# Position sums in two products, half-height gathers, and a new order around them in an attention and expert kernel

## What was changed

The bias is kept as two parts of which the first holds two of the three bfloat16 pieces, one in the upper and one in the lower 64 partitions; `eye` becomes two 64 x 64 identities above and beside each other, so that one product of 128 rows adds two pieces, and a second one of 64 rows adds the third. The gather makes 64 rows where it made the same rows twice. The values of a tile are made with both halves of the heads on their own 64 partitions, in eight smaller products where there were two, and ScalarE copies them with two instructions where it used four. In TensorE's slot the values stand behind the transposes of the weighted values, and four of the six position products behind the weighing, the last two behind the output projection. TensorE's slots 4 to 13 are a loop over registers where they were written out. The sync engine's load of `w1` part `first` of expert `i`, and what ScalarE and GpSimd do with it, come one slot pair later.

```diff
@@ constants and buffers
+PLACE = (0, 2, 1)
-        bias = sb("bias", [P, PART, NH, L], bf16)
+        bias = sb("bias", [P, 2, NH, L], bf16)
-        LOOP_A = 2
+        LOOP_A, LOOP_B = 2, 7
@@ sync engine
-            sp.wait_ge(s_lo, EARLY.index(("rest", 4)) + 1)
-            load_first(0)
-
             def slot_(i, r):
                 load_x(Tile(i, r + 3))
                 if r == 0 and (not isinstance(i, int) or DOWN0 + i < NCH):
                     if isinstance(i, int) and i == 0:
                         sp.wait_ge(s_lo, EARLY.index(("down", 2)) + 1)
-                    elif isinstance(i, int) and i >= E + 1:
-                        sp.wait_ge(s_lo, NEARLY + 2 * E + i - E)
+                    else:
+                        sp.wait_ge(s_lo, NEARLY + 2 * i - 1)
+                    load_down(DOWN0 + i, 0)
+                if r == 1 and (not isinstance(i, int) or i < E):
+                    if isinstance(i, int) and i == 0:
+                        sp.wait_ge(s_lo, EARLY.index(("rest", 4)) + 1)
                     else:
                         sp.wait_ge(s_lo, NEARLY + 2 * i)
-                    load_down(DOWN0 + i, 0)
-                if r == 1 and (not isinstance(i, int) or i + 1 < E):
-                    sp.wait_ge(s_lo, NEARLY + 2 * i + 1)
-                    load_first(i + 1)
+                    load_first(i)
@@ GpSimd, slot_
-                if r == 1 and (not isinstance(i, int) or 0 <= i < E):
-                    pool.wait_ge(s_hi, NEARLY + 2 * i + 1)
-                    first_lo(i)
+                if r == 1 and (not isinstance(i, int) or 1 <= i <= E):
+                    pool.wait_ge(s_hi, NEARLY + 2 * i)
+                    first_lo(i - 1)
@@ ScalarE, values and slot_
                 for h in range(2):
-                    for w in range(2):
-                        ins = act.activation(
-                            vbd[t.par][h * L:(h + 1) * L, w, :, h, 0:HD],
-                            bank[3][w * L:(w + 1) * L, 0:C].rearrange("p (j h d) -> p j h d", h=2, d=HD)[:, :, h, :], ACT.Copy)
+                    ins = act.activation(vbd[t.par][h * L:(h + 1) * L, :, :, h, 0:HD],
+                                         bank[3][h * L:(h + 1) * L, 0:C].rearrange("p (w j d) -> p w j d", w=2, d=HD), ACT.Copy)
-                if r == 0 and (not isinstance(i, int) or 0 <= i < E):
-                    act.wait_ge(s_raw1[0], 16 * E + 16 * (i + 1))
-                    act.activation(w1h[:, bass.ds(i, 1), :].rearrange("p a f -> p (a f)"), raw1[0][:, :],
+                if r == 0 and (not isinstance(i, int) or 1 <= i <= E):
+                    act.wait_ge(s_raw1[0], 16 * E + 16 * i)
+                    act.activation(w1h[:, bass.ds(i - 1, 1), :].rearrange("p a f -> p (a f)"), raw1[0][:, :],
                                    ACT.Copy).then_inc(s_hi, 1)
@@ VectorE, eye and bias_of
-            dve.tensor_copy(eye[:, :], ident)
+            dve.tensor_tensor(eye[:, :].rearrange("p (w l) -> p w l", w=2), ident[:, 0:L].unsqueeze(1).to_broadcast([P, 2, L]),
+                              ident[:, L:P].unsqueeze(1).to_broadcast([P, 2, L]), ALU.add)
-                dve.tensor_copy(bias[:, :, :, a:b], at[:, 0:(b - a) * PART * NH]
-                                .rearrange("p (m h t) -> p t h m", h=NH, t=PART)).then_inc(s_bias, 1)
+                parts = at[0:L, 0:(b - a) * PART * NH].rearrange("p (m h t) -> p t h m", h=NH, t=PART)
+                dve.tensor_copy(bias[0:L, :, :, a:b], parts[:, 0:2, :, :])
+                dve.tensor_copy(bias[L:P, 0, :, a:b], parts[:, 2, :, :]).then_inc(s_bias, 1)
@@ TensorE, gather
-                        for w in range(2):
-                            ins = mm(gathered(m)[w * L:(w + 1) * L, :], hot[k][:, m, :],
-                                     rel3[:, k, :, :].rearrange("p h t -> p (h t)"), start=k == 0, stop=k == 1)
+                        ins = mm(gathered(m)[0:L, :], hot[k][:, m, :],
+                                 rel3[:, k, :, :].rearrange("p h t -> p (h t)"), start=k == 0, stop=k == 1)
@@ TensorE, position
-                    for of in range(PART):
-                        mm(s_ps[:, j, :], eye[:, :],
-                           bias[:, of, :, :].rearrange("p (k j h) m -> p k j (h m)", k=2, j=PAIRS)[:, :, j, :],
-                           start=of == 0, stop=of == PART - 1)
+                    for of, rows in enumerate((P, L)):
+                        mm(s_ps[:, j, :], eye[0:rows, :],
+                           bias[0:rows, of, :, :].rearrange("p (k j h) m -> p k j (h m)", k=2, j=PAIRS)[:, :, j, :],
+                           start=of == 0, stop=of == 1)
@@ TensorE, values
-                for k in range(2):
-                    ins = mm(bank[3][:, 0:C], xnT[:, k, :], wv[:, k, :], start=k == 0, stop=k == 1)
+                for w in range(2):
+                    for k in range(2):
+                        for h in range(2):
+                            ins = mm(bank[3][h * L:(h + 1) * L, w * CH:(w + 1) * CH], xnT[:, k, w * L:(w + 1) * L],
+                                     wv[:, k, :].rearrange("p (j h d) -> p h j d", h=2, d=HD)[:, h, :, :],
+                                     start=k == 0, stop=k == 1)
@@ TensorE, slot_
                     project(soon)
-                if soon.there():
-                    values(soon)
                 if last.there():
                     weigh(last)
...
                 position(soon, range(2))
                 if last.there():
                     o_turn(last)
+                if soon.there():
+                    values(soon)
                 if old.there():
                     gate(old)
-                position(soon, range(2, PAIRS))
                 if last.there():
                     y_of(last)
+                position(soon, range(2, PAIRS))
                 if new.there():
                     xn_turn(new)
@@ TensorE, the slots
-            for s in range(0, LAST):
+            for s in range(0, 2 * LOOP_A):
+                slot_(s // 2, s % 2)
+            with pe.Fori(LOOP_A, LOOP_B) as i:
+                slot_(i, 0)
+                slot_(i, 1)
+            for s in range(2 * LOOP_B, LAST):
                 slot_(s // 2, s % 2)
```

More of the change, by code:

```diff
@@ L465, in slot_ @@
                 rstd_of(Tile(i, r + 2), v_mv, mv, veps, rstd, g_ve, g_rs, 1e-6)
-                if r == 1 and (not isinstance(i, int) or 0 <= i < E):
-                    pool.wait_ge(s_hi, NEARLY + 2 * i + 1)
-                    first_lo(i)
+                if r == 1 and (not isinstance(i, int) or 1 <= i <= E):
+                    pool.wait_ge(s_hi, NEARLY + 2 * i)
+                    first_lo(i - 1)
                 if r == 0 and (not isinstance(i, int) or 1 <= i and DOWN0 + i <= NCH):
-                    pool.wait_ge(s_hi, NEARLY + (2 * i if not isinstance(i, int) or i <= E else E + i))
+                    pool.wait_ge(s_hi, NEARLY + (2 * i - 1 if not isinstance(i, int) or i <= E + 1 else 2 * E + 2))
                     down_lo(DOWN0 - 1 + i, 0)
@@ L733, in rel_part @@
                 dve.wait_ge(s_rel, 2 * k - 1)
-                dve.tensor_tensor(relrest[k - 1][:, :, :], of[:, :, :], rel3[:, :, :, k - 1], ALU.subtract).then_inc(s_rel, 1)
+                dve.tensor_tensor(relrest[k - 1][:, :, :], of[:, :, :], rel3[:, :, :, PLACE[k - 1]], ALU.subtract).then_inc(s_rel, 1)
                 dve.wait_ge(s_rel, 2 * k)
-                dve.tensor_copy(rel3[:, :, :, k], relrest[k - 1][:, :, :]).then_inc(s_rel, 1)
+                dve.tensor_copy(rel3[:, :, :, PLACE[k]], relrest[k - 1][:, :, :]).then_inc(s_rel, 1)
             rel_part(1)
```

## What the kernel has to compute

```python
x = x + attention(layernorm(x))          # 8 images of 192 x 16 x 16, windows of 64 tokens, 12 heads of 16
    q, k, v = (proj(W) for W in (Wq, Wk, Wv))
    bias = rel_pos_bias[:, rel_coords]   # 12 x 64 x 64 out of a table of 12 x 225
    attn = einsum('bhwnld,bhwnmd->bhwnlm', q, k) / SCALE + bias
    p = softmax(attn)
    o = einsum('bhwnlm,bhwnmd->bhwnld', p, v)
    ... = einsum('bchw,oc->bohw', o, Wo) + b
t = tokens(x)
x = t + experts(layernorm(t))            # 6 experts, 192 -> 768 -> 192, top 2 by gate
```

## The kernel as it stood

| what | before |
| --- | --- |
| runs | 376.73, 379.49, 382.68 us |
| profiled execution: time, span | 381.44, 379.6 us |
| granted TensorE clock, mean over the span | 0.917 |
| PE, DVE, ACT, POOL busy | 86%, 61%, 48%, 41% |
| PE busy in 30 to 52 us, and granted clock | 14.76 of 22.00 us, 0.69 |
| PE busy in 72 to 162 us (nine stretches of 10 us) | 9.29 to 9.78 of 10 us, clock 1.00 |
| eight products with wq: in the slot at 52.63 us | 1.04 us |
| GpSimd's rstd of one tile (L429 and L431, 238 and 568 ns each) | 0.81 us |

### Profiler output for the unedited kernel

The page is one execution under the profiler, slowest core; times in us unless marked ns, Lnnn a source line. Parts: engine busy times, 40 slices in busy tenths (PEclk is TensorE's granted clock), DMA queues, the critical chain, the costliest instruction groups (busy, mean ns, idle before and its releaser), DMA issues.

```text
span 379.6 us, 10682 instructions
## 1 busy us (share of the span) xinstructions
PE 327.6 (86%) x3080; PEld 296.6 (78%) x3081; DVE 232.1 (61%) x842; ACT 181.1 (48%) x439; POOL 156.5 (41%) x201
## 2 busy tenths in 40 slices
PE   3995799999999999975189999999999999999235
PEld 2884688888888788763079999999999999999212
DVE  6945066777776677663546566666666665665155
ACT  1444357776666766641124444444545445444113
POOL 0737417555666664436202344333443333433400
PEclk9999589999999999975579999999999999999855
DMA  6715402222222211210110111111111111110095
GB/s 155 204 53 156 136 14 66 76 81 88 75 74 85 74 33 55 82 55 32 53 23 26 46 50 49 44 34 42 52 33 52 42 32 52 42 43 23 21 340 157
DMA packets 25269, 27.06 MB, mean 71 GB/s; under 512 B 3696, under 2 KB 22546, under 8 KB 25242
## 3 DMA queue, kind: packets, MB, share of 16 engines
q1 hardware_dynamic: 21498, 20.20, 18.3%
q0 software_dynamic: 3312, 6.33, 4.9%
q10 hardware_dynamic: 432, 0.15, 0.2%
HBM read 18.04 MB, written 9.08 MB: 71 GB/s over the span
## 4 chain that ended last, share of the span: by engine, by line
PE 77%; DVE 9%; DMA 4%; issue 3%; POOL 3%; ACT 1%; SPq 1%; DVEq 0%; ACTq 0%; POOLq 0%
PE bank L1032 35%; PE up_ps L1032 23%; PE up_ps L1270 6%; PE up_ps L1104 2%; PE up_ps L1096 2%; DMA w2s<-made 2%; DVE soft L1019 2%; PE bank L1154 2%; POOL w1e L439 1%; DVE osb L805 1%; PE bank L1096 1%; PE bank L1249 1%; PE bank L1250 1%; DVE inv L801 1%; PE bank L1059 1%
## 5 line engine op out<-in xcount | busy, mean ns | idle before, releaser
L512 POOL DMA_INDIRECT made<-row,dest x37 | 36.8, 994 | 97.8 <-DVE row L988 97.8
L1032 PE MATMUL bank<-w2s,split 128*128 x444 | 72.0, 311 | 1.4 <-DVE split L979 1.4
L1032 PEld LDWEIGHTS bank<-w2s,split 128*128 128x128 f32 x444 | 64.2, 189 | 1.7 <-issue 1.6
L979 DVE TENSOR_TENSOR split<-up_ps,split 128x384 fp32r<-128x384 f32 x74 | 37.8, 553 | 41.8 <-ACT split L673 41.8
L666 ACT ACTIVATE soft<-up_ps 128x768 f32<-128x768 f32 x37 | 30.0, 812 | 44.3 <-PE up_ps L1032 44.3
L1032 PE MATMUL up_ps<-w1h,split 128*128 x148 | 41.8, 364 | 1.5 <-DVE split L974 1.5
L462 POOL DMA_INDIRECT routed<-row,slot x32 | 32.9, 1027 | 12.6 <-issue 12.6
L673 ACT ACTIVATE split<-up_ps 128x384 fp32r<-128x384 f32 x74 | 32.3, 489 | 11.3 <-PE up_ps L1270 11.3
L429 POOL TENSOR_SCALAR veps<-mv 128x1 f32<-128x1 f32 x32 | 7.6, 238 | 69.0 <-DVE mv L861 44.7
L680 ACT ACTIVATE soft<-bank 128x192 f32<-128x192 f32 x37 | 12.3, 332 | 43.7 <-PE bank L1032 23.1
L1270 PE MATMUL up_ps<-cst,soft 128*128 128x128 f32 x222 | 30.3, 272 | 0.7 <-ACT soft L666 0.7
(11 more groups left out here) (171 smaller groups left out, 749.6 us busy)
## 6 DMA issues: line engine op xcount, KB each, us to landing
row<-routed SPq DMA_DIRECT2D x37, 97.0 KB
raw<-in_w SPq DMA_DIRECT2D x12, 288.0 KB, 3.2
w2s<-made SPq DMA_DIRECT2D x8, 384.0 KB, 7.6
raw<-in_w SPq DMA_DIRECT2D x12, 192.0 KB, 3.3
raw<-in_w SPq DMA_DIRECT2D x6, 384.0 KB, 2.8
xin<-in_x SPq DMA_DIRECT2D x16, 96.0 KB
out<-arena SPq DMA_DIRECT2D x4, 192.0 KB, 4.1
made<-row,dest POOLq DMA_INDIRECT x37, 2.3
```

The lines of the kernel that those rows point to most:

```text
L512: pool.indirect_dma_start(out=made[:, :], out_offset=bass.IndirectOffsetOnAxis(ap=dest[par][:, :], axis=0), in_=yrow[par][:, 0:C], in_offs ...
L979: dve.tensor_tensor(hTl[:, 3 * n:3 * n + 3, :], up_ps[:, 2 + n, 0:3 * P].rearrange("p (a b) -> p a b", a=3), hTh[:, 3 * n:3 * n + 3, :].bi ...
L1032: return pe.matmul(o, a, b_, start=start, stop=stop)
```

## Forecast, written ahead of the run

TensorE's issue order was taken to bound the attention stage, with a load ahead of it. From 379.5 us: start -9, gather -1, steady slots -1.5, loop +1.5, giving 369.5 us, range 362 to 377.

## Timing with the edit

Change in run time: +3.8%.

The changed kernel takes 398.34 us (median of ten runs, 391.92 to 404.43) where the kernel before takes 380.14 us (ten runs beside it): slower, the ratio is 1.0385, 95% interval 1.0334 to 1.0436. The ratio is that of the four runs that lay within 1.5% of the fastest (median 394.91 us, granted clock 0.909 to 0.922); the other six, and the profiled execution (span 399.2 us, granted clock 0.891), ran at a lower clock.

The account below looks back on a forecast made before the run.

Parts of the forecast that it names:

- the net of the steady slot: TensorE's repeating attention slot: fewer position sums against a longer wait before the turning, net -0.1 us a slot, -1.5 in all.
- The products of the positions: Position sums in TensorE's steady slot: three of nine go, saving about 0.35 us a slot.
- The start: Before the steady slots: tile 3's x no longer waits behind a weight load, its turn comes near 41, about 9 us gained.
- The idle 4.84 us: TensorE's idle time in the kernel before, waiting for the x of tile 3, which the change was to remove.
- The gather: The gather's products are halved, but the one-hots pace most of it: about 1 us gained.
- the values: Values in TensorE's slot, 16 half-width instructions for 4: 0.7 to 0.8 us as before if the two halves overlap.
- the loop: TensorE's new loop over slots: register waits give about 1.5 us back.
- The strongest way to no gain: Value halves don't overlap, costing 1.5 us; with loop register work each of 14 slots loses 0.7, leaving 379 us.

## Looking back

### Why the prediction was wrong

Forecast were 369.5 us, a gain; measured were 398.34 us, with a ratio of 1.0385 to the kernel before. **The main cause is the new order of TensorE's slot: it puts the values behind the turning (the transposes) of the weighted values and ahead of the gate, and the turning cannot come earlier in return.** With TensorE's order alone put back, the changed kernel took 380.43 us, ratio 0.9976; with the order alone taken into the kernel before, that one took 389.12 us, ratio 1.0201. So the order by itself shows about half of the loss; the other half came only where the new products stood in the new order. Putting the values back without the last position products left 390.06 us, ratio 1.021, so the place of those counts as well.

*The step that failed* is the net of the steady slot. The prediction took the values out of the stretch ahead of the turning, let the wait there grow "by about 0.2, since VectorE's chain is unchanged", and booked -0.1 us a slot. It took the turning to follow the weighing. In the trace of the kernel before, the turning stood 6.05 to 6.26 us behind TensorE's scores in every slot of tiles 3 to 14, and the reciprocal that leads to it began 0.4 to 0.6 us behind the end of GpSimd's second scatter. That was 0.55 to 0.70 us behind the weighing, which the reciprocal followed within 0.06 us in the slot of tile 2, which has no scatter. The scatters follow the count of the slot before, through VectorE and GpSimd, and not the weighing. So the 0.64 us by which the weighing came earlier became waiting (0.91 us instead of 0.26), and the 0.81 us of the values were added between the turning and the gate, from which VectorE's choice of experts and TensorE's count of the choices lead to the next scores: the count came 3.07 us behind the turning instead of 2.07. With the second position product made over 128 rows, the four products ahead of the turning took 0.31 us less and the wait 0.31 us more, 1.82 us together as in the change. With GpSimd's scatters moved to the end of its slot the kernel took 383.63 us, ratio 1.0058, with the values still behind the turning.

*The clock* was not in the sum for the slots at all. In the trace of the change two slots without a fall take 9.51 and 9.24 us, about 1 us more than the 8.4 before; over the 12 slots from 55.71 to 177.91 us that gives 12 x 9.4 = 113 of 122.2 us. The other 9 us, an estimate from these rows, are stretches at the lower level, with a granted clock of 0.66 over four windows of 10 us. They came after slots in which TensorE stood still 0.5 to 0.9 us ahead of the turning. But such waits are not enough: with the order alone in the old kernel the waits were as long, 0.88 to 1.02 us, and the clock stayed at 1.00. Nor are they needed: with the order put back, where the waits were 0.42 us at most, the clock fell in one slot. All falls inside the slots came in kernels with the new products; with the scatters moved there was none in the profiled execution. Which property of the new products it is, and what part the waits have, stays open. With 128-row products the profiled execution had two windows of 10 us at 0.83, but the time was about the same.

*The products of the positions* were priced at 110 ns each, so that three fewer would give 0.35 us a slot. They take 210: four take 0.84 us (82.01 to 82.85, in a slot without a wait), so that six would take 1.26 where nine at 110 took 0.99.

*The start* was right in kind and too large: 9 us forecast, 3.85 measured. The idle 4.84 us went away; but the work from 23.5 to 42 us ran with the durations of the lower clock, 1.9 us for eight projections, where before the same projections of tile 1 took 1.04. It gave 5.1 us in the kernel with the order put back, and the slots there took 4.2 of them back: the turning stood 6.13 to 6.41 us behind the scores, and the loop and one fall of the clock came on top.

*The gather* was to give 1 us and gave none: the input of tile 1 is turned at 23.54 us instead of 23.42. A product of the gather starts every 53 ns after the change, and a pair of them every 53 ns before.

*Right were* the values, 0.81 us for the 16 halves against "0.7 to 0.8 us", and the loop, 0.26 to 0.29 us of issue ahead of the scores at each of its four turns back (read with the order put back), some 1.1 us, against 1.5 us. *The strongest way to no gain* that was named, halves that don't overlap, did not come; a loss of 0.6 us a slot came from the order alone instead, and 1.65 us a slot from the whole change.

### What to carry to other kernels

Before moving work on a busy engine, look in several slots at what stands at a fixed distance from what: if a wait ends at the same place in every slot, whatever runs ahead of it, work taken away ahead of it becomes waiting. Then look for the way from that place to the next round: work put on it is added, and work beside it is not. A small wait (0.26 us here) does not show that its chain has slack; it was the work ahead of it that hid the chain. And a chain's link is best proved by moving it: VectorE, which the wait named here, had been idle for 1.17 us itself.

### What the runs showed of the hardware

- TensorE's signals are held up while GpSimd's pair of indirect scatters runs. The trace records when each semaphore is raised. After the change, in one slot, the weighing ended at 59.94 and its signal was raised at 61.24; VectorE's reciprocal started at 61.27. With the scatters moved, the scores ended at 83.57, their signal was raised at 84.79, and the row maximum started at 84.81. In the eight traces, between 50 and 166 us, 114 of 117 signals of TensorE were raised 0.45 to 1.32 us late, where the product ended between 1.6 us behind the start of the first scatter of a pair and the end of the second; all 814 further away from a scatter came within 0.07 us of the product's end. The signals of VectorE and ScalarE in the same stretches mostly came within 0.02 us. Where the scatters were over early the reciprocal followed the weighing within 0.05 us, as after the change at the lower clock (timeline of all engines):

```profile
79.67 0.96 POOL L461 DMA_INDIRECT routed<-row,slot  x1 [0.30 <-issue]
...
80.92 0.89 PE L1031 MATMUL bank<-vbd,soft 128*64 128x34 f32 x24
...
81.86 0.23 DVE L800 RECIPROCAL inv<-bank 128x12 f32<-128x12 f32 x1 [1.48 <-PE bank L1031]
```

  What of the scatter holds TensorE's signals back stays open; that the delay moves with it is shown.
- Position products that alternate between 128 and 64 rows take 210 ns instead of 110. TensorE's weight loads after the change show the gap ahead of the first 64-row load:

```profile
60.02 0.10 PEld L1031 LDWEIGHTS up_ps<-bias,eye 128*128 128x128 bf16 x1
60.33 0.52 PEld L1031 LDWEIGHTS up_ps<-bias,eye 64*128 64x128 bf16 x3 [0.21 <-issue]
```

  The Trainium skill, page "TensorEngine Tiling (Array Packing)", section "Tiling Modes" (Key Properties), says that a change of the tiling mode drains TensorE; the 0.21 us ahead of the load, and the 0.60 us for four where both products have 128 rows, agree with that; that the drain is the whole of the price is not shown.
- The granted clock and the durations don't always agree: the windows view gives 1.00 for 30 to 52 us after the change, but eight projections at 29.80 and at 39.99 us take 1.92 and 1.91 us against 1.04 later. The Trainium skill, page "TensorE: Matmul & The Clock Gate", section "Seeing it yourself", calls the trace's clock events unreliable; these rows agree.
